# Second layer's experts: the first matrix over three row blocks ahead of the branch, the fourth block's products of it behind the branch, and the branch ahead of the third block

## The chip, the cores and the metric

The kernel runs on the 8 cores of one Trainium2 chip. The cores work on separate tokens and exchange nothing. The metric is device time in microseconds, of the slowest core.

## What is computed

16384 tokens of width 1024 pass through a feed-forward layer, banded attention, and the same feed-forward layer again. The change lies in the feed-forward layer, which is:

```python
h_in   = layernorm(x)                                  # n tokens x 1024
shared = relu(h_in @ sW1 + sb1) @ sW2 + sb2
probs  = softmax(h_in @ router_W + router_b)           # 15 experts
top_p, top_i = top_k(probs, 3)
routed = sum over the 3 chosen e of  top_p[e] * (relu(h_in @ eW1[e] + eb1[e]) @ eW2[e] + eb2[e])
x = x + 0.5 * (shared + routed)
```

All matrices are 1024 x 1024. The kernel computes an expert only for the tokens that chose it.

## The kernel before

Each core holds 2048 tokens (and a halo of 64 for the attention). The program has four parts: `ffn("p1", ...)` is the first feed-forward layer, `attention(...)`, `ffn("p3", ...)` the second layer, and `tail(...)`, which gathers the routed outputs back and does the rest of the shared expert. Each engine runs its own program (`pe_prog`, `act_prog`, `dve_prog`, `sp_prog`, `pool_prog`), written from one list of items, `seq`; the engines meet by semaphores alone.

In the second layer (`split` is true) an expert has room for 640 rows: `subs3` gives it a main piece of 4 blocks of 128 rows and a rest piece of one block. 2048 tokens with 3 choices among 15 experts make 409.6 rows an expert on average. How many rows an expert really has stands in `nint`; TensorE, ScalarE and GpSimd load it into a register `cnt` and branch on it. An expert of the second layer goes, on TensorE:

- `m1`, the first matrix over the main piece (`mm1`, L533): for each of 8 groups of 128 outputs, 8 matmuls of 512 columns add up in one of two PSUM banks. ScalarE applies ReLU from the bank into `H` (`relu1`, L685) and frees the bank.
- `bi`, two small products that add the experts' bias for a token block (L675).
- `gt`, transposes of gathered rows for the next expert (L659, 8 of 128x128 for a block): the rest block and block 0, then after a block's products blocks 1 and 2, then block 3. ScalarE copies each result to `XT` (L754). `bt` is one transpose for the bias (L667).
- `m2`, the second matrix (`mm2`, L550): for each block of 128 rows two times 8 matmuls of 512 columns, into three PSUM banks in turn. VectorE copies each bank to one of two buffers `Ys` (L995), and SyncE stores the buffer to `Yd3` (L1043). VectorE copies and SyncE stores all five blocks of every expert, the ones that were not computed too.
- Behind the third block of `m2` comes the branch (L638). With up to 384 rows two stand-in matmuls (`skipped`, L509) raise the semaphores of all that is left out. With more, the fourth block's `m2` runs, and a second branch inside does the same for the fifth block, whose `m1` and `m2` run only with more than 512 rows.

ScalarE has a branch of its own at the rest piece's `m1`: either it waits for the stand-in and raises its eight semaphores, or it does the fifth block's eight activations. Behind it stands a copy of one element (L746). Any ScalarE function that comes first behind a branch has a table load ahead of it in the trace.

Weights lie in a ring of 4 slots of 2 MB. For experts 4, 8, 11 and 14 (`DIRECT`) they come in float32 over GpSimd's queue (`issue_w`, L330), the first matrix two experts ahead, once that slot's last user is done, and the second one expert ahead. For the others SyncE loads a bfloat16 copy (`load_wb`, L313). GpSimd also gathers the rows of the expert after next (L1069, L1072, L1075), each block when the transposes of the expert before it have read the buffer.

## Time and profile before

| | |
|---|---|
| runs before | 2066.36, 2042.81, 2058.4 us; median 2058.4 |
| profiled execution, its time | 2032.32 us |
| its span, on the slowest core (core 6) | 2030.8 us |
| spans of the eight cores | 1995.7 to 2030.8 us |
| TensorE matmuls on core 6 | 1649.0 us busy, 81% of the span, 10200 of them |
| second layer's experts on core 6 | end at about 1910 us; the tail follows |

The span runs from the first to the last instruction of a core; the time of the execution also holds what lies around it. Times within the profile are microseconds from the span's start. Matmuls are pipelined, so a row's busy time overlaps the next row a little; how far apart two rows start is the surer measure. The idle time in square brackets is that ahead of the row, with what ended it; "issue" means that the profile shows nothing that the engine waited for.

### The profile page before, as it was taken

How to read it: one execution, taken by the hardware profiler on the slowest of the kernel's cores; microseconds unless marked ns; L12 is line 12 of the kernel's file. 1: busy time of each engine (PE TensorE's matmuls, PEld its weight loads, DVE VectorE, ACT ScalarE, POOL GpSimd, SP SyncE). 2: the span in 40 equal slices, each digit the busy share in tenths (PEclk: the TensorE clock that was granted, in tenths of full speed). 3: DMA queues.
4: the chain of work that ended last, by engine and by line, in shares of the span. 5: the costliest groups of instructions: out<-in, count | busy, mean ns of one | idle time of the engine just before them, and what ended most of it. 6: DMA issues, size and time to landing. Idle time of an engine off the chain costs nothing. (4 is left out here: it accounts for less than half of the span.)

```text
span 2030.8 us, 29916 instructions; the slowest of 8 cores (1995.7 to 2030.8 us)
## 1 busy us (share of the span) xinstructions
PE 1649.0 (81%) x10200; PEld 825.4 (41%) x10200; DVE 699.5 (34%) x1323; ACT 744.9 (37%) x1497; POOL 446.3 (22%) x427
## 2 busy tenths in 40 slices
PE   1687989997999871587889998579999999899790
PEld 0333434443444330354445554344444444444340
DVE  4173212111211115344545333364222222221266
ACT  2512222232223211256667667432343433334210
POOL 1002111111111104144444334101111111110253
PEclk9897999998999995798989998789999999999895
DMA  9996999999999999459998789995589898977698
GB/s 239 212 143 119 200 211 235 178 210 194 242 177 203 195 185 204 123 114 136 141 134 133 92 107 158 152 169 146 178 237 256 282 200 269 216 259 165 202 316 287
DMA packets 129025, 386.73 MB, mean 190 GB/s; under 512 B 11093, under 2 KB 11349, under 8 KB 124760
## 3 DMA queue, kind: packets, MB, share of 16 engines
q0 software_dynamic: 94848, 220.93, 64.9%
q1 hardware_dynamic: 31816, 154.94, 22.3%
q10 hardware_dynamic: 2192, 8.65, 1.4%
q8 instruction: 101, 1.65, 0.4%
q14 instruction: 68, 0.56, 0.1%
HBM read 431.34 MB, written 138.02 MB: 280 GB/s over the span
## 5 line engine op out<-in xcount | busy, mean ns | idle before, releaser
L550 PE MATMUL bk<-m,m 128*128 128x512 bf16 x1856 | 432.8, 387 | 28.0 <-DVE m L995 25.4
L533 PE MATMUL bk<-m,m 128*128 128x512 bf16 (+1 forms) x2048 | 435.0, 373 | 12.1 <-issue 7.6
L995 DVE COPY m<-bk 128x512 f32<-128x512 f32 x270 | 181.1, 689 | 460.2 <-PE bk L550 248.8
L533 PEld LDWEIGHTS bk<-m,m 128*128 128x128 bf16 x2048 | 194.6, 99 | 240.5 <-issue 22.9
L550 PEld LDWEIGHTS bk<-m,m 128*128 128x128 bf16 x1856 | 178.4, 99 | 238.6 <-issue 53.7
L685 ACT ACTIVATE m<-bk,m 128x512 bf16<-128x512 f32 (+1 forms) x256 | 170.6, 667 | 267.6 <-PE bk L533 267.1
L754 ACT COPY m<-bk 128x1024 bf16<-128x1024 bf16 x135 | 133.8, 1013 | 276.5 <-PE bk L659 273.4
L1075 POOL DMA_INDIRECT m<-zd,m x105 | 101.8, 970 | 398.7 <-issue 204.7
L1399 PE MATMUL bk<-m,m 128*128 128x256 bf16 (+1 forms) x1088 | 136.6, 282 | 34.5 <-ACT m L1535 15.8
L1004 DVE TENSOR_TENSOR m<-bk,m 128x512 f32<-128x512 f32 (+1 forms) x66 | 42.2, 685 | 345.8 <-PE bk L675 345.8
L1671 POOL TENSOR_TENSOR m<-m,m 128x768 bf16<-128x768 bf16 x64 | 103.4, 1616 | 190.8 <-DVE m L1648 190.8
L1552 ACT ACTIVATE m<-bk,m 128x192 bf16<-128x192 f32 x256 | 104.3, 420 | 83.0 <-DVE m L1641 82.9
L1399 PEld LDWEIGHTS bk<-m,m 128*128 128x128 bf16 x1088 | 101.7, 102 | 59.6 <-issue 38.8
L659 PE MATMUL bk<-m,m 128*128 128x128 bf16 x1080 | 80.5, 223 | 38.5 <-DMA m<-zd,m 36.6
L606 PE MATMUL bk<-m,m 128*128 128x512 bf16 (+1 forms) x448 | 95.0, 367 | 15.1 <-DMA m<-sW 12.5
L330 POOL DMA_DIRECT2D m<-eW x38 | 35.2, 927 | 303.6 <-PE bk L533 164.5
L630 PE MATMUL bk<-m,m 128*128 128x512 bf16 (+1 forms) x400 | 96.1, 395 | 7.1 <-ACT m L732 6.8
L659 PEld LDWEIGHTS bk<-m,m 128*128 128x128 bf16 x1080 | 68.4, 100 | 68.7 <-issue 52.0
L1641 DVE TENSOR_REDUCE m<-bk 128x2 f32<-128x384 f32 x128 | 65.4, 553 | 80.5 <-PE bk L1448 75.4
L1666 POOL DMA_INDIRECT m<-Yd,m x51 | 57.4, 1126 | 154.4 <-DVEq L1585 107.2
L569 PE MATMUL bk<-m,m 128*128 128x128 bf16 (+1 forms) x264 | 28.7, 276 | 68.9 <-ACT m L715 34.9
L732 ACT ACTIVATE m<-bk,m 128x512 bf16<-128x512 f32 (+1 forms) x56 | 35.3, 634 | 126.3 <-PE bk L606 126.2
(170 smaller groups left out, 1678.9 us busy)
## 6 DMA issues: line engine op xcount, KB each, us to landing
m<-eW POOLq DMA_DIRECT2D x38, 2048.0 KB, 30.0
Yd<-m SPq DMA_DIRECT2D x135, 512.0 KB, 8.5
m<-wb SPq DMA_DIRECT2D x30, 2048.0 KB, 15.7
wb<-eW POOLq DMA_DIRECT2D x72, 512.0 KB, 11.4
m<-x ACTq DMA_DIRECT2D x4, 2048.0 KB, 24.5
zd<-m SPq DMA_DIRECT2D x32, 256.0 KB, 11.0
wb<-eW POOLq DMA_DIRECT2D x4, 2048.0 KB, 66.7
out<-m SPq DMA_DIRECT2D x16, 512.0 KB, 8.9
```

The costliest lines, as they stand in the source:

```text
L533: mm = pe.matmul(bank[2 + n % 2][:, 0:w], wt[:, c, dh * P:(dh + 1) * P], XT[:, c, 0:w] if subs[i][2] == 4 else XT5[:, c, :], start=(c == 0 ...
L550: mm = pe.matmul(ybank[q % 3], H[:, c, b * P:b * P + P], wt[:, c, 512 * n:512 * n + 512], start=(c == 0), stop=(c == DC - 1))
L606: mm = pe.matmul(bank[2 + n % 2][:, 0:w], wt[:, c, dh * P:(dh + 1) * P], zT[:, c, c0:c0 + w], start=(c == 0), stop=(c == DC - 1))
L630: mm = pe.matmul(ybank[q % 3][0:w, :], H[:, c, b * P:b * P + w], wt[:, c, 512 * n:512 * n + 512], start=(c == 0), stop=(c == DC - 1))
L659: mm = pe.transpose(pt[:, c, :], xg[h][:, c * P:(c + 1) * P], ident)
L685: s.activation(H[:, dh, 0:w], bank[2 + n % 2][:, 0:w], AF.Relu, bias=eb1c[:, dh, subs[i][0]:subs[i][0] + 1]).then_inc(*(hr.again() if agai ...
L754: s.copy(xt(i, b), pt).then_inc(*tev.up((ps, n)))
L995: v.tensor_copy(Ys[yb % 2][:, 512 * n:512 * n + 512], ybank[q % 3]).then_inc(*yev.up((ps, q)))
L1075: g.indirect_dma_start(xg[h], None, zd, bass.IndirectOffsetOnAxis(ap=idx[:, b0 + b:b0 + b + 1], axis=0)).then_inc(*gx[h].up((ps, i), 16))
L1399: mm = pe.matmul(bk[:, 0:w], wt[:, c, do * P:(do + 1) * P], zTg[g % 2][:, c, c0:c0 + w], start=(c == 0), stop=(c == DC - 1))
L1552: ins = s.activation(esc[u % 2][:, e, :], sbk(u)[e // 2][:, 192 * (e % 2):192 * (e % 2) + 192], AF.Exp, bias=nmx[u % 2][:, e:e + 1], accum ...
L1671: g.tensor_tensor(out=esc[u % 2], in0=esc[u % 2], in1=ssm[u % 2].unsqueeze(2).broadcast_to((P, 4, 192)), op=ALU.mult).then_inc(*nrm.up(u))
```

## The change

The main piece's first matrix always runs over 384 columns (`mm1(pe, i, 3)`, `relu1` with a width of `3 * P`). The branch on 384 rows moves from behind the third block's `m2` to ahead of it, as a new item `m1x`. Its short side holds the fourth block's transposes for the next expert, the third block's `m2` and the stand-ins, which now also raise the fourth block's eight semaphores of the first matrix. Its long side holds the fourth block's products of the first matrix (`mm1_fourth`, 64 of 128 columns), the same transposes, `m2` of the third and fourth block, and inside it the second branch as before. ScalarE's branch moves to the same place: its short side copies the transposes out, waits and raises 16 semaphores; its long side does `relu_fourth` (eight activations of 128 columns), the copy, and the fifth block's branch. The transposes of block 3 take their place in the order (`tseq`) with `m1x`. Loads, gathers, stores and VectorE's program stay as they are.

```diff
--- before.py
+++ after.py
@@ -433,13 +433,15 @@
                 if rest:
                     seq.append(("gt", rest[e], 0))
                 for b in range(4):
-                    turn = [b] if not rest else [[0], [1, 2], [3], []][b]
+                    turn = [b] if not rest else [[0], [1, 2], [], []][b]
                     if e + 1 < NE:
                         for t in turn:
                             seq.append(("gt", main[e + 1], t))
                         if rest and b == 2:
                             for j in bias_of[e + 1]:
                                 seq.append(("bt", j))
+                    if rest and b == 2:
+                        seq.append(("m1x", i))
                     seq.append(("m2", i, b))
                 if rest:
                     seq.append(("m1", rest[e]))
@@ -460,6 +462,9 @@
 
             ts = hs = ys = 0
             for it in seq:
+                if it[0] == "m1x" and it[1] + 2 < nsub:
+                    tseq[("gt", it[1] + 2, 3)] = ts
+                    ts += 1
                 if it[0] == "t":
                     tseq[it] = ts
                     ts += 1
@@ -483,6 +488,10 @@
                     for dh in range(8):
                         hseq[("m1", it[1], dh)] = hs
                         hs += 1
+                elif it[0] == "m1x":
+                    for dh in range(8):
+                        hseq[("m1x", it[1], dh)] = hs
+                        hs += 1
                 elif it[0] == "m2":
                     for n in range(2):
                         yseq[it + (n,)] = ys
@@ -551,6 +560,31 @@
                                            wt[:, c, 512 * n:512 * n + 512],
                                            start=(c == 0), stop=(c == DC - 1))
                         mm.then_inc(*(m2d.again() if again else m2d.up((ps, i, b, n))))
+
+            def mm1_fourth(pe, i):
+
+                wt = wslot((ps, subs[i][0], 1))
+                pe_need_w(pe, (ps, subs[i][0], 1))
+                for dh in range(8):
+                    n = hseq[("m1x", i, dh)]
+                    if dh >= 2:
+                        pe.wait_ge(*hr.at((ps, n - 2)))
+                    for c in range(DC):
+                        mm = pe.matmul(bank[2 + n % 2][:, 0:P], wt[:, c, dh * P:(dh + 1) * P],
+                                       XT[:, c, 3 * P:4 * P], start=(c == 0), stop=(c == DC - 1))
+                    mm.then_inc(*m1d.again())
+
+            def turn_rows(pe, i, b, again=False):
+
+                n = tseq[("gt", i, b)]
+                h = home(i, b)
+                pe.wait_ge(*gx[h].at((ps, i)))
+                if n >= 2:
+                    pe.wait_ge(*turned(n - 2))
+                pt = bankh[n % 2].rearrange("p (c t) -> p c t", t=P)
+                for c in range(DC):
+                    mm = pe.transpose(pt[:, c, :], xg[h][:, c * P:(c + 1) * P], ident)
+                mm.then_inc(*(tdn.again() if again else tdn.up((ps, n))))
 
             def pe_prog(pe):
                 cnt = pe.alloc_register(f"rows_of_expert_{ps}")
@@ -614,7 +648,7 @@
                         elif nb == 4:
                             if i == 0:
                                 pe.wait_ge(*idr.at(ps))
-                            mm1(pe, i, 4)
+                            mm1(pe, i, 3)
                             pe.reg_load(cnt, nint[0:1, r:r + 1])
                     elif k == "s2":
                         _, g, b, n = it
@@ -632,32 +666,33 @@
                         mm.then_inc(*m2d.up((ps, "s", g, b, n)))
                     elif k == "m2":
                         _, i, b = it
-                        if not split or (subs[i][2] == 4 and b < 3):
+                        if not split or (subs[i][2] == 4 and b < 2):
                             mm2(pe, i, [b])
-                        elif subs[i][2] == 4:
-                            with pe.If_lt(cnt, 3 * P + 1):
-                                skipped(pe).then_inc(*m1d.up_all([(ps, i + 1, dh) for dh in range(8)]))
-                                skipped(pe).then_inc(*m2d.up_all([(ps, i, 3, 0), (ps, i, 3, 1),
-                                                                  (ps, i + 1, 0, 0), (ps, i + 1, 0, 1)]))
+                    elif k == "m1x":
+                        i = it[1]
+                        with pe.If_lt(cnt, 3 * P + 1):
+                            if i + 2 < nsub:
+                                turn_rows(pe, i + 2, 3)
+                            mm2(pe, i, [2])
+                            skipped(pe).then_inc(*m1d.up_all([(ps, i, 8 + dh) for dh in range(8)]
+                                                             + [(ps, i + 1, dh) for dh in range(8)]))
+                            skipped(pe).then_inc(*m2d.up_all([(ps, i, 3, 0), (ps, i, 3, 1),
+                                                              (ps, i + 1, 0, 0), (ps, i + 1, 0, 1)]))
+                        with pe.Else():
+                            mm1_fourth(pe, i)
+                            if i + 2 < nsub:
+                                turn_rows(pe, i + 2, 3, True)
+                            mm2(pe, i, [2], True)
+                            pe.wait_ge(*hr.at((ps, hseq[("m1x", i, 7)])))
+                            mm2(pe, i, [3], True)
+                            with pe.If_lt(cnt, 4 * P + 1):
+                                skipped(pe).then_inc(*m1d.again(8))
+                                skipped(pe).then_inc(*m2d.again(2))
                             with pe.Else():
-                                mm2(pe, i, [3], True)
-                                with pe.If_lt(cnt, 4 * P + 1):
-                                    skipped(pe).then_inc(*m1d.again(8))
-                                    skipped(pe).then_inc(*m2d.again(2))
-                                with pe.Else():
-                                    mm1(pe, i + 1, 1, True)
-                                    mm2(pe, i + 1, [0], True)
+                                mm1(pe, i + 1, 1, True)
+                                mm2(pe, i + 1, [0], True)
                     elif k == "gt":
-                        _, i, b = it
-                        n = tseq[it]
-                        h = home(i, b)
-                        pe.wait_ge(*gx[h].at((ps, i)))
-                        if n >= 2:
-                            pe.wait_ge(*turned(n - 2))
-                        pt = bankh[n % 2].rearrange("p (c t) -> p c t", t=P)
-                        for c in range(DC):
-                            mm = pe.transpose(pt[:, c, :], xg[h][:, c * P:(c + 1) * P], ident)
-                        mm.then_inc(*tdn.up((ps, n)))
+                        turn_rows(pe, it[1], it[2])
                     elif k == "bt":
                         j = it[1]
                         n = tseq[("bi", j)]
@@ -678,13 +713,30 @@
 
             def relu1(s, i, again=False):
 
-                w = P * subs[i][2]
+                w = 3 * P if split and subs[i][2] == 4 else P * subs[i][2]
                 for dh in range(8):
                     n = hseq[("m1", i, dh)]
                     s.wait_ge(*m1d.at((ps, i, dh)))
                     s.activation(H[:, dh, 0:w], bank[2 + n % 2][:, 0:w], AF.Relu,
                                  bias=eb1c[:, dh, subs[i][0]:subs[i][0] + 1]
                                  ).then_inc(*(hr.again() if again else hr.up((ps, n))))
+
+            def relu_fourth(s, i):
+
+                for dh in range(8):
+                    n = hseq[("m1x", i, dh)]
+                    s.wait_ge(*m1d.at((ps, i, 8 + dh)))
+                    s.activation(H[:, dh, 3 * P:4 * P], bank[2 + n % 2][:, 0:P], AF.Relu,
+                                 bias=eb1c[:, dh, subs[i][0]:subs[i][0] + 1]).then_inc(*hr.again())
+
+            def turned_out(s, i, b, again=False):
+
+                n = tseq[("gt", i, b)]
+                s.wait_ge(*tdn.at((ps, n)))
+                if i == 0:
+                    s.wait_ge(*idr.at(ps))
+                pt = bankh[n % 2].rearrange("p (c t) -> p c t", t=P)
+                s.copy(xt(i, b), pt).then_inc(*(tev.again() if again else tev.up((ps, n))))
 
             def act_prog(s):
                 cnt = s.alloc_register(f"rows_of_expert_act_{ps}")
@@ -737,21 +789,26 @@
                             s.reg_load(cnt, nint[0:1, subs[i][0]:subs[i][0] + 1])
                         if subs[i][2] == 4:
                             relu1(s, i)
-                        else:
+                    elif k == "m1x":
+                        i = it[1]
+                        with s.If_lt(cnt, 3 * P + 1):
+                            if i + 2 < nsub:
+                                turned_out(s, i + 2, 3)
+                            s.wait_ge(*m1d.at((ps, i + 1, 7)))
+                            s.nop().then_inc(*hr.up_all([(ps, hseq[("m1x", i, dh)]) for dh in range(8)]
+                                                        + [(ps, hseq[("m1", i + 1, dh)]) for dh in range(8)]))
+                        with s.Else():
+                            relu_fourth(s, i)
+                            if i + 2 < nsub:
+                                turned_out(s, i + 2, 3, True)
                             with s.If_lt(cnt, 4 * P + 1):
-                                s.wait_ge(*m1d.at((ps, i, 7)))
-                                s.nop().then_inc(*hr.up_all([(ps, hseq[("m1", i, dh)]) for dh in range(8)]))
+                                s.wait_ge(*m1d.at((ps, i + 1, 7)))
+                                s.nop().then_inc(*hr.again(8))
                             with s.Else():
-                                relu1(s, i, True)
-                            s.copy(cwT[0:1, 2, 0:1], cwb[0:1, 0, 0:1])
+                                relu1(s, i + 1, True)
+                        s.copy(cwT[0:1, 2, 0:1], cwb[0:1, 0, 0:1])
                     elif k == "gt":
-                        _, i, b = it
-                        n = tseq[it]
-                        s.wait_ge(*tdn.at((ps, n)))
-                        if i == 0:
-                            s.wait_ge(*idr.at(ps))
-                        pt = bankh[n % 2].rearrange("p (c t) -> p c t", t=P)
-                        s.copy(xt(i, b), pt).then_inc(*tev.up((ps, n)))
+                        turned_out(s, it[1], it[2])
                     elif k == "bt":
                         j = it[1]
                         n = tseq[("bi", j)]
```

## Rows read from the trace of the kernel before

**Rows 1.** Spans and granted clock of the cores: core, us, mean granted TensorE clock.

```profile
core 1: 2026.9 us, clock 0.924
...
core 6: 2030.8 us, clock 0.922
```

**Rows 2.** Stretches of core 6: length, busy time by engine, granted clock, DMA share, GB/s.

```profile
1572.00:1630.00 58.00, 58.00 (x328) 28.02 (x326) 16.17 (x25) 23.97 (x32) 9.24 (x10) 1.00 0.85 273
1630.00:1700.00 70.00, 62.58 (x336) 29.10 (x335) 16.30 (x25) 24.00 (x33) 11.10 (x12) 0.95 0.92 221
```

**Rows 3.** Timeline of core 6, TensorE, sixth expert (short): start, length, instructions, idle before.

```profile
1571.87 13.99 PE L533 MATMUL bk<-m,m 128*128 128x512 bf16 x64
1585.79 0.60 PE L675 MATMUL bk<-m,m 16*128 16x512 bf16 x2
...
1595.72 3.63 PE L550 MATMUL bk<-m,m 128*128 128x512 bf16 x16
1599.28 0.20 PE L509 MATMUL bk<-m 128*16 128x16 bf16 x2
1599.41 13.99 PE L533 MATMUL bk<-m,m 128*128 128x512 bf16 x64
```

**Rows 4.** Groups by line and shape, core 6, 1300 to 2030 us.

```profile
L550 PE MATMUL bk<-m,m 128*128 128x512 bf16 x896 | 204.8, 383 | 12.5 <-DVE m L995 10.8 <-ACT m L685 1.6
...
L533 PE MATMUL bk<-m,m 128*128 128x128 bf16 x128 | 8.4, 219 | 3.5 <-ACT m L685 3.5
```

**Rows 5.** The same groups of core 1, 1300 to 2030 us.

```profile
L550 PE MATMUL bk<-m,m 128*128 128x512 bf16 x928 | 212.3, 383 | 12.2 <-DVE m L995 9.7 <-ACT m L685 2.5
...
L533 PE MATMUL bk<-m,m 128*128 128x128 bf16 x192 | 12.7, 219 | 5.3 <-ACT m L685 5.3
```

**Rows 6.** Timeline of core 6, TensorE, in the attention: matmuls of 256 columns.

```profile
1058.70 1.92 PE L1399 MATMUL bk<-m,m 128*128 128x256 bf16 x16
1060.55 0.53 PE L1478 MATMUL bk<-m,m 128*64 128x128 bf16 x8
```

**Rows 7.** Timeline of core 6, thirteenth expert: the fifth block's first matrix.

```profile
1829.32 1.06 PE L533 MATMUL bk<-m,m 128*128 128x128 bf16 x16
...
1830.01 1.28 ACT L685 ACT_TABLE_LOAD   x1 [6.44 <-PE bk L533]
...
1831.81 1.05 PE L533 MATMUL bk<-m,m 128*128 128x128 bf16 x16 [1.44 <-ACT m L685]
...
1834.25 1.05 PE L533 MATMUL bk<-m,m 128*128 128x128 bf16 x16 [0.16 <-ACT m L685]
```

**Rows 8.** Timeline of core 6, TensorE: third and fourth block of two long experts.

```profile
1623.26 7.08 PE L550 MATMUL bk<-m,m 128*128 128x512 bf16 x32
...
1696.31 3.12 PE L550 MATMUL bk<-m,m 128*128 128x512 bf16 x8 [3.56 <-DVE m L995]
```

**Rows 9.** Timeline of core 6, TensorE: three long idle times.

```profile
1661.87 15.66 PE L533 MATMUL bk<-m,m 128*128 128x512 bf16 x64 [3.85 <-issue]
...
1777.49 1.01 PE L659 MATMUL bk<-m,m 128*128 128x128 bf16 x8 [7.49 <-DMA m<-zd,m]
...
1920.06 16.65 PE L1734 MATMUL bk<-m,m 128*128 128x512 bf16 x64 [9.18 <-issue]
```

**Rows 10.** Waits of core 6, 1446 to 1908 us: total, times, longest.

```profile
PE bk L550 <- DVE m L995: 10.8, 5, 3.6
...
PE bk L533 <- issue: 7.6, 3, 3.9
```

**Rows 11.** The page, parts 1 and 3: busy time by engine; DMA queues.

```profile
PE 1649.0 (81%) x10200; PEld 825.4 (41%) x10200; DVE 699.5 (34%) x1323; ACT 744.9 (37%) x1497; POOL 446.3 (22%) x427
...
q8 instruction: 101, 1.65, 0.4%
```

**Rows 12.** Timeline of core 6, GpSimd: float32 weights, a gather behind them.

```profile
1727.99 0.94 POOL L330 DMA_DIRECT2D m<-eW  x1 [2.52 <-PE bk L509]
...
1745.46 1.00 POOL L1075 DMA_INDIRECT m<-zd,m  x1 [0.30 <-issue]
```

## The prediction

> **What bounds the kernel now.** I read the spans of the cores first [rows 1]: the time is that of the slowest core, core 6 with 2030.8 us, and core 1 is 3.9 us behind it, so both must be followed. Then the stretches of core 6 inside the second layer's experts [rows 2]: from 1572 to 1630 us TensorE is busy for 58.00 of 58.00 us at the full granted clock, so there a microsecond of matmul is a microsecond of time; from 1630 to 1700 it is busy for 62.58 of 70 at a mean granted clock of 0.95, while the DMA engines are at 0.92. The experts are bound by TensorE, with waits around the experts whose weights come in float32. Then the timeline of one expert [rows 3]: 64 matmuls of the first matrix run from 1571.87 to 1585.79 (13.92 us, 217.5 ns each), the third block's 16 products of the second matrix start at 1595.72, two stand-ins run at 1599.28, and the next expert's first matrix follows at once.
>
> How many experts are short is read from counts. On core 6 the second matrix has 896 matmuls [rows 4]; three blocks of 15 experts are 720, so 11 more blocks ran. The 128-column form of the first matrix ran 128 times, that is for two fifth blocks. So nine experts have over 384 rows ("long" below), six have not ("short"). Core 1 has 928 and 192 [rows 5]: 13 more blocks, three of them fifth ones, so ten long and five short.
>
> **The change, part by part.** *The first matrix over 384 columns, in every expert.* No 384-column stream of this length is in the trace. In proportion a matmul would take 163.1 ns. Sixteen of 256 columns take 1058.70 to 1060.55, 115.6 ns each [rows 6], and halfway between that and 217.5 is 166.6. I take 165, nearer to that line because a narrow matmul costs more than its share: 64 take 10.56 us, which saves 3.36 us (ends 3.26 and 3.48). ScalarE's eight activations become shorter with it; its work stays under TensorE's 1.3 us per group of eight.
>
> *The fourth block's 64 products, in long experts only.* The trace has their double: the fifth block's first matrix, 64 matmuls of 128 columns with a 128-column activation behind each eight [rows 7]. It runs from 1829.32 to 1834.25 plus 1.05, of which some 0.07 is the overlap: 5.9 us. Groups of 16 after the second come 1.22 apart ((1834.25 - 1831.81) / 2), but the second begins 2.49 after the first, with 1.44 of idle: ScalarE's table load of 1.28 us, which begins only 0.69 after the first matmul, behind its wait. Without it the whole is 4 x 1.22 = 4.9. The ends are 4.9 and 5.9, and I take 5.9, because the new activation also stands first behind a branch, after its wait. So a long expert loses 5.9 - 3.36 = 2.54 us here, where a short one gains 3.36.
>
> *The branch ahead of the third block.* Into the long side TensorE jumps without a gap today: 32 products in one piece of 7.08 us [rows 8]. The new jump into it passes 26 matmuls instead of two, still little, and sixteen matmuls of the second block stand ahead of it to cover it; I cost it at nothing, and if that cover is gone the price is that of the stall below.
>
> *The way out of the branch, in short experts.* Today a short expert jumps over the fourth block's 16 products and the fifth's 80: 96 matmuls and 96 weight loads. Three such jumps of the six on core 6 end in idle time put down to "issue", 7.6 us in all, the longest 3.85 [rows 9, 10]; behind that one the first matrix took 15.66 instead of 13.99, as after other long gaps the clock is lower. The other short experts follow without a gap [rows 3]. So a skip of this length is caught by the instruction fetch in half of the cases. After the change the skip holds 64 + 8 + 16 + 16 + 80 = 184 matmuls and as many loads, 1.9 times as long. The instruction queue moves 1.65 MB in 101 packets, 16.3 KB each, for 20,400 matmuls and loads of TensorE [rows 11], so at most 81 bytes for one: the skip was at most 15.6 KB, less than a packet, and will be up to 29.8 KB, more than one. I take it that all six stall. A stall costs 7.6 / 3 = 2.5 us plus a third of 1.67 for the clock, 3.1; ends per stall are 0 and the 9.18 us of the longest "issue" gap that follows a branch, at the change of program part [rows 9].
>
> The Trainium skill has a rule that speaks against this edit: the page "Runtime: NRT & Kernel Launch", section "Instruction fetch mechanics", says that the sequencer fetches instructions in order in 16 KiB blocks, and that a taken branch whose target is not in the current two-page window forces a DMA fetch before execution goes on. The packets of 16.3 KB agree with it [rows 11]. By this rule all short experts stall, as in the sum; by the count of stalls today alone half would, and the sum would be 9.3 us less on core 6.
>
> *A stall that goes.* In five of core 6's long experts TensorE waits ahead of the fourth block's second half, 10.8 us in all, the longest 3.56 [rows 8, 10]: VectorE can't empty a bank because one of its two output buffers is still being stored (512 KB each). The new order puts 5.9 us of other matmuls between the second block's products and the third's, more than the longest of these waits. I count all five as gone: -10.8 on core 6, and -9.7 on core 1 [rows 5]. What is late next there is the queue below.
>
> *Moves that cost nothing.* The fourth block's eight transposes for the next expert go from ahead of the third block into both sides of the branch; their ScalarE copy, with a table load of 1.28 [rows 7] ahead of it in a short expert, lies beside the third block's 3.56 us (1595.72 to 1599.28 [rows 3]); uncovered, each would cost those 1.28 and the copy. The gather that waits for these transposes leaves the GpSimd queue up to 5.9 us later in a long expert; behind it stand the next fifth-block gather and float32 weights, which wait for the end of the expert anyway. SyncE's stores and weight loads keep their order.
>
> *The queue that gives gains back.* Float32 weights and gathers share GpSimd's queue. Weights issued at 1727.99 are followed by a second matrix and then by a gather issued at 1745.46 [rows 12]; TensorE waits for that gather until 1777.49, for 7.49 us [rows 9]. The first transfer starts with the end of the ninth expert's work, ahead of any gain of the two experts that follow, so what those two gain on core 6 (2 x 3.36, less the new stall of 3.1: 3.6 us) only lengthens this wait.
>
> **The sum.** Core 6: short experts 6 x -3.36 = -20.2; long ones 9 x 2.54 = +22.9; waits gone -10.8; three new fetch stalls 3 x 3.1 = +9.3; given back in the queue +3.6. Together +4.8, a span of 2035.6. Core 1: 5 x -3.36 = -16.8; 10 x 2.54 = +25.4; -9.7; half of five new stalls +7.8: +6.7, a span of 2033.6. The slowest core stays core 6 with +4.8 us. The profiled execution took 2032.32 us, 1.5 outside the span, and was 26 us under the median of the runs shown (2058.4); I put the difference on the median: 2063 us. A change within 1%, some 20 us, is about what a measurement of this kernel can't tell from none.
>
> **The rivals.** *The skips stay as cheap as they are and ScalarE is in time.* For it speaks that half of today's skips and all jumps into the long side cost nothing. Without new stalls core 6's terms are -8.1 and the queue takes back 6.7 instead of 3.6: -1.4. With 4.9 instead of 5.9 for each of nine fourth blocks it is -10.4, and core 1 -11.1. The slowest span is then 2020.4, the time 2048; if the queue took nothing back, 2041.
>
> *The fetch also catches the long side, and slower is the result.* A long expert consumes its 64 narrow matmuls in 5.9 instead of 13.9 us and then jumps over the fifth block as before, from another place in its packets. If each of ten long experts on core 1 paid the longest stall of this kind, 3.85, the span would be 2072.1 and the time 2100. It makes the kernel slower by over 1% from some 1.8 us per long expert on ((20.6 - 2.8) / 10). Against it: fifth-block runs use up instructions as fast and show no "issue" idle [rows 7], and the jump over the fifth block never shows one today.
>
> *The store waits only move.* They come back in the next expert, because the first matrix is 3.36 us shorter and two buffers still serve five stores. Then up to 10.8 of the sum return, 2074; this is inside the range.
>
> **How the numbers follow.** The forecast, 2063, has 0.55, with the third rival inside it at 0.1. The first rival has 0.25 and the second 0.2. The range of 2040 to 2088 leaves out the far part of the second and the last of the first. Faster by over 1% (under 2038): 0.1, from the end of the first rival and from runs that differ by themselves (those shown lie between 2042.81 and 2066.36); slower by over 1% (over 2079): 0.2; within 1%: 0.7.
>
> **What would show it.** On core 6: 64 matmuls of 384 columns in about 10.6 us; 704 of 128 columns, nine new runs of 5.9 us with one gap of about 1.4 in each; "issue" gaps ahead of the first matrix after all six short experts; the wait of the second matrix for VectorE near zero; the wait for the gather near 1777 longer. I am wrong if the short experts go on without a gap, if ScalarE is ahead of the first fourth-block product, or if gaps appear in long experts.

## The result, and the profile after

| | before | changed |
|---|---|---|
| median of 26 runs | 2052.84 us | 2067.49 us |
| profiled execution, its time | 2032.32 us | 2070.31 us |
| slowest core, its span | core 6, 2030.8 us | core 1, 2068.7 us |
| mean span of the eight cores | 2018.3 us | 2042.7 us |

The changed kernel takes 1.0106 of the time of the kernel before, 95% interval 1.0075 to 1.0137: slower by about 22 us (0.0106 of 2052.84) where +4.8 was forecast, at a time inside the range of 2040 to 2088. Some executions, of every kernel, are slower with the cores of a die at a lower granted clock; the medians count all executions, the ratios and what is given of e3's time only the others, and since the one profile of e9 fell on a slow one, e9 has no row in the ledger below. The profiled execution of before was one of its quickest, so the two profiles lie further apart than the medians. What follows goes by stages of the trace, not by the difference of two spans.

Core 6 and core 1 again, against [rows 1] (core, span, granted clock):

```profile
core 1: 2068.7 us, clock 0.916
...
core 6: 2046.6 us, clock 0.914
```

The groups of core 6 by line and shape from 1300 to 2048 us, against [rows 4]: the second matrix (L559), the main first matrix (L542), the fourth block's products (L573), and the fifth's (L542 again):

```profile
L559 PE MATMUL bk<-m,m 128*128 128x512 bf16 x896 | 202.7, 381 | 2.3 <-ACT m L720 1.6 <-DVE m L1052 0.7
L542 PE MATMUL bk<-m,m 128*128 128x384 bf16 x960 | 175.2, 348 | 29.4 <-issue 28.8 <-ACT m L818 0.6
...
L573 PE MATMUL bk<-m,m 128*128 128x128 bf16 x576 | 38.0, 219 | 15.9 <-ACT m L729 15.9
...
L542 PE MATMUL bk<-m,m 128*128 128x128 bf16 x128 | 8.6, 218 | 3.7 <-ACT m L720 3.5
```

Nine fourth blocks (576 / 64) and two fifth ones, as counted. The waits of TensorE on core 6 from 1425 to 1932 us, against [rows 10] (total, times, longest):

```profile
PE bk L542 <- issue: 28.8, 10, 4.3
PE bk L573 <- ACT m L729: 15.9, 27, 1.4
PE bk L542 <- ACT m L720: 3.5, 6, 1.4
PE bk L586 <- DMA m<-zd,m: 2.1, 1, 2.1
...
PE bk L559 <- DVE m L1052: 0.7, 1, 0.7
```

The wait for VectorE has gone (10.8 to 0.7); "issue" rose from 7.6 us in 3 gaps to 28.8 in 10. Where the ten stand is read from TensorE's timeline. A long expert first (start, length, instructions, idle before), against [rows 3, 7, 8]:

```profile
1438.79 1.07 PE L573 MATMUL bk<-m,m 128*128 128x128 bf16 x16
1441.30 1.05 PE L573 MATMUL bk<-m,m 128*128 128x128 bf16 x16 [1.44 <-ACT m L729]
1442.52 1.05 PE L573 MATMUL bk<-m,m 128*128 128x128 bf16 x16 [0.16 <-ACT m L729]
1443.73 1.05 PE L573 MATMUL bk<-m,m 128*128 128x128 bf16 x16 [0.16 <-ACT m L729]
1444.62 0.61 PE L586 MATMUL bk<-m,m 128*128 128x128 bf16 x8
1445.07 7.07 PE L559 MATMUL bk<-m,m 128*128 128x512 bf16 x32
1452.07 0.20 PE L518 MATMUL bk<-m 128*16 128x16 bf16 x2
1452.20 10.57 PE L542 MATMUL bk<-m,m 128*128 128x384 bf16 x64
```

The fourth block's run begins without a gap, takes 5.83 us (1438.79 to 1444.62) with ScalarE's table load showing as 1.44, and the third and fourth block's second matrix is one piece. Then the way into a first matrix behind a short expert, and behind two long ones:

```profile
1670.43 0.20 PE L518 MATMUL bk<-m 128*16 128x16 bf16 x2
1673.51 3.31 PE L542 MATMUL bk<-m,m 128*128 128x384 bf16 x10 [2.88 <-issue]
1680.92 11.85 PE L542 MATMUL bk<-m,m 128*128 128x384 bf16 x54 [4.10 <-issue]
```

```profile
1546.61 0.20 PE L518 MATMUL bk<-m 128*16 128x16 bf16 x2
1551.11 11.84 PE L542 MATMUL bk<-m,m 128*128 128x384 bf16 x64 [4.30 <-issue]
1585.65 0.20 PE L518 MATMUL bk<-m 128*16 128x16 bf16 x2
1586.87 10.56 PE L542 MATMUL bk<-m,m 128*128 128x384 bf16 x64 [1.02 <-issue]
```

Six of the ten gaps stand where they were expected, behind the six short experts (1.86, 1.99, 2.88, 3.92, 2.98 and 3.73, together 17.4 us). Two more (4.10 and 2.00) come 10 and 24 matmuls *into* the first matrix, and two (4.30 and 1.02) behind *long* experts, whose skip over the fifth block is as long as it was. On all eight cores the changed kernel has the same picture: each of the 52 ways from a short expert into the next expert's first matrix has a gap (0.4 to 5.7 us), and the gap 10 matmuls into expert 8 (counted from 0) stands on all eight. In the kernel before 28 of the 52 have one, and not by chance: every short expert ahead of experts 3, 4, 8 and 14 stalls, on every core, and none ahead of 1, 2, 6, 10 and 11. The gaps have a second price: six first matrices that follow one or hold one run at a lower granted clock (0.74 to 0.89 over their stretches, means between its two levels of 1.2 and 2.4 GHz) and take 11.84 to 15.16 us of work instead of 10.57, 13.9 us more in all; in the kernel before the same excess was 2.0.

What ends these gaps can be seen in the DMA queues. The first fence is the kernel before, core 6, inside the gap of 3.85 us ahead of 1661.87; the second the changed kernel, core 6, inside the gap of 4.30 ahead of 1551.11 (queue: packets, MB, share):

```profile
q8 instruction: 1, 0.02, 2.2%
```

```profile
q8 instruction: 1, 0.02, 1.7%
```

One 16 KB packet of the instruction queue moves in each. In the second gap TensorE's last instruction ends at 1546.81, the packet starts at 1547.94, takes 1.07, and the next matmul starts 2.1 us after it. On all eight cores, of the "issue" gaps over 0.9 us ahead of the second layer's matmuls, 24 of 27 before and 55 of 63 after have such a packet start inside them or at most 1.5 us ahead of them, and work goes on 2.0 us (median) after the packet has landed. From 1446 to 1908 us core 6 fetches 30 packets before and 40 after.

**The stage in a ledger.** From here on "stage" is the second layer's experts on a core, from the first matmul of expert 0's first matrix to the last product of a second matrix; experts are counted from 0. The table has the mean over eight cores in us, worked out from TensorE's timelines: the length, the idle time (gaps over 0.25 us) by what ended it, and the rest, which is matmuls and small gaps.

| kernel | stage | issue | VectorE | gathers, weights | ScalarE | rest |
|---|---|---|---|---|---|---|
| before | 500.7 | 9.3 | 11.3 | 5.1 | 5.1 | 469.9 |
| changed | 516.5 | 23.1 | 1.1 | 13.8 | 17.7 | 460.8 |
| e1 short branches | 514.2 | 10.3 | 4.5 | 25.0 | 17.2 | 457.2 |
| e2 early table load | 502.9 | 22.7 | 1.6 | 13.5 | 5.2 | 459.9 |
| e3 before, longer skip | 516.3 | 33.3 | 4.7 | 0.0 | 5.1 | 473.2 |
| e4 before, shifted code | 503.0 | 4.6 | 14.6 | 9.0 | 5.0 | 469.8 |
| e5 = e1 and e2 | 503.0 | 6.2 | 6.5 | 25.5 | 4.9 | 459.9 |
| e6 before, no float32 | 469.0 | 3.5 | 0.6 | 0.0 | 4.9 | 460.0 |
| e7 changed, no float32 | 481.7 | 14.4 | 0.6 | 0.0 | 17.2 | 449.5 |
| e8 e1, no float32 | 468.1 | 3.2 | 0.6 | 0.0 | 17.2 | 447.1 |
| e10 e5, all converted | 458.2 | 2.1 | 1.4 | 0.0 | 4.9 | 449.8 |
| e11 e5, rows first | 523.4 | 7.8 | 7.3 | 42.4 | 4.9 | 461.0 |
| e12 before, rows first | 501.0 | 9.1 | 7.0 | 9.7 | 4.9 | 470.3 |

Changed against before: +15.8 us, of it issue +13.8, ScalarE +12.6, gathers +8.7, VectorE -10.2, the rest -9.1. That is the low end of what the ratio gives (15 to 28 us). The stage's start also lay 8 us later in the profile of after, behind code that did not change; in the profiles of the other runs (e10 apart) its mean start moves between 1397 and 1412 us without a clear pattern, so nothing is built on it, and how much of the 22 us lies ahead of the stage stays open. Each row is one execution, and the executions behind one ratio spread over some 30 us, so a few us in a length prove little; the columns by cause, means over eight cores, are the surer reading.

### The profile page after: what moved, and what is told of

It is laid out like the page before. It is cut to its first block and busy times, and to the rows that moved or that the text cites. A ratio compares the mean times of both kernels' runs of the same rounds, so it can differ in the third digit from the quotient of the medians.

```text
span 2068.7 us, 31677 instructions; the slowest of 8 cores (2023.3 to 2068.7 us)
## 1 busy us (share of the span) xinstructions
PE 1660.8 (80%) x10934; PEld 872.6 (42%) x10934; DVE 699.5 (34%) x1323; ACT 785.1 (38%) x1601; POOL 444.5 (21%) x427
## 5 line engine op out<-in xcount | busy, mean ns | idle before, releaser
L559 PE MATMUL bk<-m,m 128*128 128x512 bf16 x1888 | 441.8, 389 | 8.0 <-DVE m L1052 4.4
L542 PE MATMUL bk<-m,m 128*128 128x512 bf16 (+2 forms) x2112 | 394.1, 348 | 26.1 <-issue 19.7
L542 PEld LDWEIGHTS bk<-m,m 128*128 128x128 bf16 x2112 | 200.7, 100 | 209.6 <-issue 42.5
L559 PEld LDWEIGHTS bk<-m,m 128*128 128x128 bf16 x1888 | 183.8, 100 | 221.8 <-issue 35.0
L720 ACT ACTIVATE m<-bk,m 128x384 bf16<-128x384 f32 (+2 forms) x264 | 160.6, 610 | 252.7 <-PE bk L542 252.0
L1456 PEld LDWEIGHTS bk<-m,m 128*128 128x128 bf16 x1088 | 101.3, 102 | 56.5 <-issue 36.3
L640 PE MATMUL bk<-m,m 128*128 128x512 bf16 (+1 forms) x448 | 95.1, 367 | 14.1 <-DMA m<-sW 11.4
L586 PEld LDWEIGHTS bk<-m,m 128*128 128x128 bf16 x1080 | 68.3, 100 | 84.7 <-issue 70.9
L664 PE MATMUL bk<-m,m 128*128 128x512 bf16 (+1 forms) x400 | 96.4, 396 | 7.1 <-ACT m L784 6.8
L784 ACT ACTIVATE m<-bk,m 128x512 bf16<-128x512 f32 (+1 forms) x56 | 35.5, 638 | 124.8 <-PE bk L640 122.6
## 6 DMA issues: line engine op xcount, KB each, us to landing
wb<-eW POOLq DMA_DIRECT2D x72, 512.0 KB, 11.3
```

Of the source, the lines that this page charges most:

```text
L542: mm = pe.matmul(bank[2 + n % 2][:, 0:w], wt[:, c, dh * P:(dh + 1) * P], XT[:, c, 0:w] if subs[i][2] == 4 else XT5[:, c, :], start=(c == 0 ...
L559: mm = pe.matmul(ybank[q % 3], H[:, c, b * P:b * P + P], wt[:, c, 512 * n:512 * n + 512], start=(c == 0), stop=(c == DC - 1))
L586: mm = pe.transpose(pt[:, c, :], xg[h][:, c * P:(c + 1) * P], ident)
L640: mm = pe.matmul(bank[2 + n % 2][:, 0:w], wt[:, c, dh * P:(dh + 1) * P], zT[:, c, c0:c0 + w], start=(c == 0), stop=(c == DC - 1))
L664: mm = pe.matmul(ybank[q % 3][0:w, :], H[:, c, b * P:b * P + w], wt[:, c, 512 * n:512 * n + 512], start=(c == 0), stop=(c == DC - 1))
L720: s.activation(H[:, dh, 0:w], bank[2 + n % 2][:, 0:w], AF.Relu, bias=eb1c[:, dh, subs[i][0]:subs[i][0] + 1]).then_inc(*(hr.again() if agai ...
```

## The experiments

Three theories stand against each other. The *fetch* theory: the loss is instruction fetches behind longer skips. The *table* theory: it is ScalarE's table load ahead of the fourth block's activations. The *queue* theory: whatever TensorE gains, the float32 weights in GpSimd's queue take back, so that the gathers decide.

**e1, two short branches.** The fourth block's products get a branch of their own; the branch for `m2` stays where it was before. TensorE's skip in a short expert falls from 404 instructions at a stretch to 136 and 217, counted in the two programs.

```diff
-                        if not split or (subs[i][2] == 4 and b < 2):
+                        if not split or (subs[i][2] == 4 and b < 3):
...
+                        elif subs[i][2] == 4:
+                            with pe.If_lt(cnt, 3 * P + 1):
...
-                            if i + 2 < nsub:
-                                turn_rows(pe, i + 2, 3)
-                            mm2(pe, i, [2])
-                            skipped(pe).then_inc(*m1d.up_all([(ps, i, 8 + dh) for dh in range(8)]
-                                                             + [(ps, i + 1, dh) for dh in range(8)]))
+                            skipped(pe).then_inc(*m1d.up_all([(ps, i, 8 + dh) for dh in range(8)]))
```

> The changed kernel with its long piece of skipped code cut in two: a first branch holds the fourth block's 64 narrow products alone, then the transposes and the third block run for every expert, then comes the second branch as in the kernel before. Fetch theory (skips longer than one instruction packet stall TensorE): the jumps are short again, the stalls inside the first matrix and behind long experts go, and the idle time put down to issue on core 6 falls from 28.8 us to 8 to 14; ratio to the kernel before 0.995 to 1.002. Table theory (the narrow products with their 1.44 us wait for ScalarE's table load are what costs): nothing changes, ratio 1.01. Queue theory (a faster first matrix only meets the float32 weights earlier): ratio 1.01, with longer waits for gathers.

Measured: 2068.63 us, ratio to before 1.0086 (1.0036 to 1.0135). The issue idle fell from 23.1 to 10.3 us, near before's 9.3. So long skips made the new gaps. But the wait for gathered rows rose from 13.8 to 25.0, and the stage is only 2.3 us shorter, a difference within the spread. On core 6, 1425 to 1932 us, it reads:

```profile
PE bk L585 <- DMA m<-zd,m: 16.9, 3, 8.6
```

The fetch theory has the gaps right, the queue theory the time.

**e2, the table load early.** A one-element copy is added on ScalarE right behind the branch into the fourth block's side, ahead of its activations (the copy behind the branches stays), and the bias transposes, which ScalarE copies out, go behind the branch, so that the table is there when the fourth block's activations come.

```diff
-                        if rest and b == 2:
+                    if rest and b == 2:
+                        seq.append(("m1x", i))
+                        if e + 1 < NE:
                             for j in bias_of[e + 1]:
                                 seq.append(("bt", j))
-                    if rest and b == 2:
-                        seq.append(("m1x", i))
...
+                            s.copy(cwT[0:1, 2, 0:1], cwb[0:1, 0, 0:1])
                             relu_fourth(s, i)
```

> The changed kernel with a one-element copy ahead of the fourth block's activations, and the bias transpose behind the branch, so that ScalarE loads its table before the first narrow products are done. Table theory: the 1.44 us go in each long expert (nine on core 6, 13 us) and the whole loss of 1% with them, ratio to the kernel before about 1.000. Fetch theory: the 13 us go too, but the 28.8 us of issue idle stay, so ratio 1.003 to 1.007. Queue theory: the gain is taken back by waits for gathers, ratio 1.01.

Measured: 2055.85 us, ratio 1.0057 (1.0018 to 1.0095). ScalarE's idle fell from 17.7 to 5.2, the stage by 13.6, and nothing took it back; issue stayed at 22.7. On core 6 the line of 15.9 us above became:

```profile
PE bk L573 <- ACT m L729: 3.7, 23, 0.2
```

The table load behind the branch cost 12 us a core.

**e3, the kernel before with a longer skip.** 94 stand-ins that never run are put into the fifth block's side, some 190 instructions more to jump over; not one product changes.

```diff
                                     mm2(pe, i + 1, [0], True)
+                                    with pe.If_lt(cnt, 64 * P):
+                                        skipped(pe)
+                                    with pe.Else():
+                                        for _ in range(94):
+                                            skipped(pe)
```

> The kernel before with 95 matmuls that are never needed, placed in the fifth block's side of the branch, so that a short expert skips 190 matmuls instead of 96 and a long one 174 instead of 80; nothing else changes (experts with over 512 rows run one stand-in matmul more). Fetch theory: all short experts and many long ones stall, issue idle on core 6 rises from 7.5 us to 25 to 45, ratio 1.010 to 1.020. Table and queue theories: ratio 1.000 within the noise, issue idle stays near 8.

Measured: 2060.24 and 2053.15 us, where the kernel before had a median of 2040.8 beside it; issue 33.3 instead of 9.3, the stage 15.6 us longer. TensorE's waits on core 6, 1425 to 1932 us:

```profile
PE bk L533 <- issue: 35.6, 15, 6.2
PE bk L1739 <- issue: 9.6, 1, 9.6
PE bk L550 <- DVE m L1000: 4.9, 3, 2.1
```

Fifteen gaps instead of three, behind long experts too (their skip grew from 175 to 368): length of code alone, with no work in it, lengthens the stage as much as the whole change. (The longer side also moves all code behind it; e4 changes the place without the length.) And while TensorE stood still, the waits for VectorE and for gathers (5.1 to 0.0) shrank.

**e4, the kernel before with its code shifted.** 62 stand-ins that never run, once, behind the first expert's first matrix and ahead of every expert's branch. Every skip keeps its length and gets another address.

```diff
+                            if i == 0:
+                                with pe.If_lt(cnt, 64 * P):
+                                    skipped(pe)
+                                with pe.Else():
+                                    for _ in range(62):
+                                        skipped(pe)
```

> The kernel before with 63 matmuls that are never needed, once, behind the first expert's first matrix, so that all code of the other experts lies about half an instruction packet further on. Fetch theory: which experts stall is a matter of address; the stalls ahead of experts 3, 8 and 14 (counted from 0) on core 6 move to others, for instance ahead of 6, 10 or 11. Rival (the idle time put down to issue is a wait for the weights of the float32 experts 4, 8, 11, 14): the same experts stall as before, 8 and 14 for certain.

Measured (one run, 2060.63 us): issue 4.6 instead of 9.3. In the kernel before all eight cores have a gap ahead of experts 3, 8 and 14; here none has, but all eight have one ahead of expert 6, four ahead of 1 and six ahead of 11. The stand-ins ahead of expert 6 and its first matrix on core 6:

```profile
1582.40 0.20 PE L509 MATMUL bk<-m 128*16 128x16 bf16 x2
1583.92 13.97 PE L533 MATMUL bk<-m,m 128*128 128x512 bf16 x63 [1.32 <-issue]
```

The four and the six are the cores on which the expert ahead of it is short. So among skips of one length the place in the code sets which one stalls. Long experts, whose skip is 175 instructions, have no gap behind them in either kernel; that those in the changed kernel come from the new place fits this, but e4 doesn't show it, and e7 below bears on it. Nor was the idle saved time saved: the stage is 503.0 us, not under 500.7, with 3.3 us more of waiting for VectorE and 3.9 more for gathers against 4.7 less of issue.

**e5, both repairs.** e1's branches and e2's copy together; of e2's diff the order of the items changes, since e1 leaves block 3's transposes there.

```diff
+                        if e + 1 < NE:
+                            seq.append(("gt", main[e + 1], 3))
                             for j in bias_of[e + 1]:
                                 seq.append(("bt", j))
```

> Puts the two earlier repairs together: two short branches instead of one long one (so TensorE's skips shorten from 404 instructions to 136 and 217) and ScalarE's table load moved to right behind the branch of the fourth block. Stage means so far (second layer's experts, eight cores): before 500.7 us, changed kernel 516.5, short branches alone 514.2 (issue 10.3, gathers 25.0, ScalarE 17.2), early table alone 502.9 (issue 22.7, gathers 13.5, ScalarE 5.2). Theory A, the repairs add and nothing is late after them: issue 10, ScalarE 5, gathers stay at 25, stage 502, ratio to the kernel before 1.000 to 1.003. Theory B, every microsecond saved on TensorE comes back as waiting for the gathered rows, which are late by a fixed time of GpSimd's queue: ScalarE falls by 12 and gathers rise by as much to 35 or more, stage 512 to 515, ratio 1.007 to 1.010. Theory C, the gathers are not late by a fixed time but by chance of each run, and fall back to 13 or less: stage 490, ratio 0.995.

Measured: 2057.12 us, ratio 1.0043 (1.0005 to 1.0081); issue 6.2, ScalarE 4.9, gathers 25.5, stage 503.0. This is its theory A, with a ratio a little over the 1.003 of its upper end: the repairs add (11.2 off e1), and the gathers stay at what e1 had. Against before TensorE now waits 8 us less for VectorE and fetches and needs 10 us less for the rest, and waits 20 us more for gathers. On all cores these gather waits stand in experts 4, 8 and 11 only.

**e6, e7, e8: the float32 weights taken out of GpSimd's queue.** In before, changed and e1, experts 4, 8, 11 and 14 get their weights on SyncE's queue from a neighbour's bfloat16 copy, so these four experts' outputs are not theirs. The loads also have half the bytes then.

```diff
-            return tag[1] in MID.values() or (tag[0] in ("p3", "t") and tag[1] not in DIRECT)
+            return tag[1] in MID.values() or tag[0] in ("p3", "t")
...
+                e = e - 1 if e in DIRECT else e
                 sy.wait_ge(*cvt[e].at("end"))
...
-                    if first and r + 1 < NE and (load_x or r + 1 in DIRECT):
+                    if first and r + 1 < NE and load_x:
```

> The kernel before, with one thing changed: in the second layer the weights of experts 4, 8, 11 and 14 are not converted from float32 on GpSimd's DMA queue but taken, on SyncE's queue, from the converted copies of experts 3, 7, 10 and 13 (so these four experts compute with a neighbour's weights). Same instructions on TensorE. Queue theory (gathered rows are late because they stand behind those weight loads in GpSimd's queue): waiting of the transposes for the gathers falls from 5.1 us on a mean to under 1, the stage from 500.7 to about 496, issue idle stays near 9. Rival (gathers are late because their buffers come free late, or because of the memory's bandwidth): gather waits stay at 4 to 6 us.

> The changed kernel with the same replacement of the four experts' weight loads. Queue theory: gather waits fall from 13.8 us to under 2, issue (23) and ScalarE (17.5) stay, the stage is 516.5 - 12 = 504 to 505; the difference to the kernel before with the same replacement is then what fetches, table loads and matmuls make alone, 13.8 + 12.6 - 10.2 - 9.1 = +7 us, and no longer +15.8. Rival: gather waits stay above 10 us and the difference stays near 16.

> The two short branches with the same replacement of the four experts' weight loads. Queue theory: gather waits fall from 25.0 us to under 2, so the shorter skips now show: issue 10, VectorE 4 to 5, ScalarE 17, stage 490 to 494, 10 to 13 us under the changed kernel with the same replacement. Rival (the waits come back somewhere whatever the queue does): gather waits over 10 us or another wait of that size, stage within 4 us of the changed kernel's.

Measured, one run each: 2001.74, 2046.28 and 2028.36 us. The waits for gathers are 0.0 in all three, as the queue theory says (less traffic could have done that too; e11 and e12 tell the two apart), but its sizes were far off: the stages fell by 31.7, 34.8 and 46.1 us. With the float32 loads went also nearly all of before's wait for VectorE (11.3 to 0.6: it stands behind stores), a third and more of the issue idle (23.1 to 14.4 in the changed kernel) and some 10 us of the rest, with a granted clock of 0.99 to 1.00 on the cores in before's stage instead of 0.97 or 0.98. TensorE's waits in e7, core 6, 1425 to 1932 us:

```profile
PE bk L574 <- ACT m L730: 15.9, 27, 1.5
PE bk L543 <- issue: 11.9, 9, 2.7
```

Without the queue the change still costs 12.7 us (e7 against e6): issue +10.9, ScalarE +12.3, the rest -10.5. The fetch and table theories have their part without the queue's help.

TensorE's instructions in e7 are those of the changed kernel, in the same order. Yet on the four cores where expert 3 is long, the changed kernel has a gap of 1.9 to 4.3 us ahead of expert 4 and e7 has none. Core 6, against the rows from 1546.61 on above:

```profile
1553.22 0.20 PE L519 MATMUL bk<-m 128*16 128x16 bf16 x2
1553.36 10.57 PE L543 MATMUL bk<-m,m 128*128 128x384 bf16 x64
```

In e6 the gaps ahead of expert 14, 2.0 to 4.3 us on all eight cores of the kernel before, are gone as well. So the place alone does not decide: the loads that run beside it count too.

And e8 shows the gain that e1 had to give back: its stage is 13.6 us under e7's.

**e9, e10: converted copies for these experts.** e5 with two (8, 14) or all four of these experts converted to bfloat16 during the attention, like the nine others.

```diff
-CONV_1, CONV_A, CONV_3, DIRECT = (12,), (0, 1, 2, 3, 5, 6, 7, 9, 13), (10,), (4, 8, 11, 14)
+CONV_1, CONV_A, CONV_3, DIRECT = (12,), (0, 1, 2, 3, 4, 5, 6, 7, 8, 9, 11, 13, 14), (10,), ()
...
-                    seq += [cvs.pop(0) for _ in range(2 if u % 8 == 7 else 1)]
+                    seq += [cvs.pop(0) for _ in range((u + 1) * len(CONV_A) // 8 - u * len(CONV_A) // 8)]
```

> The two short branches with the early table load (e5), and two of the four experts whose weights are converted from float32 on the way (8 and 14) get a converted copy during the attention part like the nine others, so that in the second layer only experts 4 and 11 still send float32 loads through GpSimd's queue. With all four gone the stage of the kernel before went from 500.7 to 469.0 us and that of the short branches from 514.2 to 468.1. Theory A, the attention part has room (in the profile of before the DMA engines are about half idle from 800 to 900 us and about 28% idle from 1100 to 1300, some 110 us in all; a copy of one expert takes about 29 us of all engines, worked out from 9 experts of 4 MB written at 14 MB per 100 us): the stage shrinks by half of what four gave, 503 to about 482, the part ahead of it stays within 5 us, ratio to the kernel before 0.990 to 0.997. Theory B, the copies are in the attention part's way: it grows by up to 57 us and the ratio is 1.01 to 1.02.

> As e9, with all four experts (4, 8, 11 and 14) converted during the attention part, so that no float32 load is left in the second layer. Theory A (room for all, 4 times 29 us against some 110 us of idle DMA time): gather waits 0, issue 3, ScalarE 5, stage 456 to 460, ratio 0.975 to 0.985. Theory B (in the way): attention grows by up to 115 us, ratio 1.01 to 1.04 although the stage is as short as in A. Between them: attention grows by 40 us, ratio 1.00.

Measured: ratios 1.0267 (1.0169 to 1.0365) for e9 and 1.0452 (1.0345 to 1.0559) for e10. e10's stage is 458.2 us as forecast, 10.8 under e6's 469.0, but it starts at 1529 us instead of 1398 (means of eight cores): theory B, and 16 us beyond its 115. The idle DMA time of the attention was no room.

**e11, e12: another order in the queue.** Half of the second float32 matrix goes behind the gathers of the next expert's first three blocks; in e5, and alone in before.

```diff
+                        if b == 2 and behind_third:
+                            issue_w(g, *behind_third, part=1)
...
+                        if split and i + ahead < nsub:
+                            late = ((ps, r + 1, 2), eW2[r + 1])
+                            issue_w(g, *late, part=0)
```

> As e5 (two short branches, early table load), and GpSimd's queue put in another order around the four float32 experts: of expert d's second weight matrix only the first half is sent at the start of expert d-1, the second half goes behind the gathers of the first three row blocks of expert d+1. In e5 every wait for gathered rows (25.5 us a core on a mean, 1 to 19 us each) stands in experts 4, 8 and 11, whose transposes want the rows of the next expert, queued behind 8 MB of float32 weights. Queue theory: these rows now have 2 MB less ahead of them, some 12 us by the 23 us that a whole matrix takes, so the waits fall to 3 to 9 us; the second half lands a few us later than it did, and may add up to 3 us per float32 expert in front of the second matrix (6 to 9 in all at worst); stage 503 to 483-490, ratio to the kernel before 0.990 to 0.998, which would be the first version faster than both. Rival, the memory's bandwidth is used up and the order only decides who waits: what the gathers lose the second matrices of experts 4, 8, 11 and 14 gain, stage 498 to 505, ratio 1.000 to 1.006.

> The kernel before with the same new order on GpSimd's queue and nothing else, the control for e11. Its waits for gathered rows are 5.1 us on a mean, so by the queue theory they fall to under 1 and the stage from 500.7 to 496 or 497, if the second half of the weights still lands in time (TensorE is slower here, so it has 5 us more); ratio 0.996 to 0.999. If e11 is 5 us or more below it, the changed order of the products is worth something once its three costs are taken away. Rival: waits move to the second matrices, stage 500 to 505, ratio 1.000 to 1.003.

Measured: 1.0165 (1.0099 to 1.0231) for e11, 0.9996 (0.9957 to 1.0035) for e12. The waits for gathered rows are gone from both, and TensorE waits for the second matrix instead, in the same experts 4, 8 and 11. Core 6 of e11, 1425 to 1932 us:

```profile
PE bk L562 <- DMA m<-eW: 38.7, 3, 20.9
PE bk L545 <- issue: 6.7, 4, 3.5
```

The rival holds, and e11 goes past it: 42.4 us of waiting instead of 25.5. The order in the queue decides only who waits, and weights that come late cost more than rows that come late. No version beat the kernel before.

## Why the prediction was right or wrong

By its steps, on core 6:

| step | predicted | measured |
|---|---|---|
| first matrix over 384 columns, 15 times | -3.36 each | -3.41 each (13.92 to 10.51 at full clock) |
| fourth block's products, 9 times | +5.9 each | +5.83 each, 1.44 of it the table load |
| waits for VectorE gone | -10.8 | -10.1 |
| stalls of the fetch | +9.3 | idle +21.2, slower matrices +11.9 |
| given back in the queue | +3.6 | -6.0 here, +8.7 on a mean |
| sum | +4.8 | +18.3; the stage grew by 16.1 |

*The width and the fourth block.* Right to 0.1 us each, and so was the reading that ScalarE's table load shows in every long expert. e2 shows that part: one copy added ahead of the activations removes 12 us.

*The wait for VectorE.* Right where it was claimed: it went with the new order and did not come back while the fetches held TensorE up. e1 and e5, which stall less, have 4.5 and 6.5 us of it again, so the third rival had a point.

*The way out of the branch* is the step that failed, in its size. All six short experts stall, as it said, 2.9 us of idle each where 2.5 were counted (17.4 us together). What it left out are stalls elsewhere, 11.4 us: two inside a first matrix, with a second packet in or just ahead of the gap, so that these jumps seem to lead close to a packet's end, and two behind long experts, whose skip did not grow. Gaps in long experts were a rival here, argued against because "the jump over the fifth block never shows one today", and one of the three signs of being wrong that the prediction named; this sign came. "Today" was a weak argument: e4 shows that skips of one length stall at one place and not at another, and every place had moved; in e7, without the float32 loads, the gap of 4.30 ahead of expert 4 is gone, while the one of 1.02 ahead of expert 5 is still 0.70. The other part left out is the clock: a third of 1.67 us a stall was counted, and six slow matrices made 11.9 more than before. The rule that spoke against this edit stands in the Trainium skill on the page "Runtime: NRT & Kernel Launch", section "Instruction fetch mechanics": a taken branch out of the window of two 16 KiB pages waits for a fetch. The packets in the gaps agree with it, and as it asks where the target lies, so does e4. The prediction drew from it that all six short experts stall; that does not follow, since a skip of at most 29.8 KB, its own bound, can end inside a window of two such pages. That all six do stall is what the trace shows. And e7, where the same jumps end in fewer and shorter gaps, shows that the target's page is not all that counts.

*The queue.* Its mechanism was right: e11 and e12, which change only the order, show that the gathers wait behind float32 weights, e6 to e8 agree, and in e1 and e5 time saved ahead of experts 4, 8 and 11 returns there. Its size was taken from one core. On core 6, whose fetches made it late, the wait fell by 6.0 us, and the wait near 1777 us that was to grow is gone; on the mean over the cores the wait grew by 8.7, and in e5 by 20.4. That is also why the first rival promised too much: with short skips and ScalarE in time (e5), the time is still 1.0043 of before's.

*The slowest core* was to stay core 6 and was core 1 in the profile; core 1's stage grew from 511.7 to 528.8 us, core 6's from 499.8 to 515.9.

*The time.* That 2067 us fell close to the forecast of 2063 is in part luck: the median it started from, of three runs, was 5.6 us above that of 26, and on core 6 the gathers gave 6.0 us where 3.6 were to be lost. The change itself was slower by more than four times what was forecast (22 for 4.8), and by its ratio just outside the "within 1%" that had a chance of 0.7; the interval reaches to both sides of that line.

What stays open: the exact rule, of place and of traffic, by which one skip of 175 or 217 instructions stalls and another does not; what lies ahead of the stage; and why the rest of the stage is 10 us shorter without float32 loads, which the clock explains in part only.

## What to carry to other kernels

Work moved behind a branch is paid for in code as well as in matmuls: count the instructions that the short path jumps over, and look in the trace for instruction packets inside the "issue" gaps. A stall seen at one place says that a skip of this length can stall, not which one will; every edit ahead of it, and every change of the traffic beside it, can move the stalls. And where a stage is fed by a queue that is just in time, price a gain at the place where the queue ends, on every core: what is saved ahead of it is lent, not won.

## What the runs showed of the hardware

- A skip that misses costs more than its gap: 1 to 4.3 us of idle on core 6 of the changed kernel, and where the granted clock falls behind it, 1.3 to 4.6 us more in the next 64 matmuls.
- Which skips of short experts stall is the same on all eight cores (28 of 52 before, at four places) and changes when the code is shifted (e4) and when other loads move (e6, e7).
- Instruction fetches share the DMA engines with the data: 16 KB packets of an instruction queue stand among those of the same 16 engines. With the float32 loads gone the same code stalls less (23.1 to 14.4 us, 10.3 to 3.2). The Trainium skill, "DMA: Bandwidth & Descriptors", section "Queues, rings and completion order", says that each DMA engine goes round its queues one whole packet at a time. By that a fetch would wait behind data packets; the fall agrees with it but doesn't single it out.
- Against bfloat16 copies on SyncE's queue, the float32 loads cost this stage 32 to 46 us, of which the waits named after them in the profile are 5 to 25; the others go under VectorE, "issue" and a lower clock.
